# First-tile queries centred on TensorE, and four of six flags summed by VectorE

### What is the reference?

```python
x = x + xattn(layernorm(x), ctx, ctx, mask)       # causal, key mask, softmax, scale 1/16
x = x + ffn(layernorm(x), ...)
# ffn: h = silu(x W1 * s1) * (x W2 * s2); h = gelu(h H1 * t1); h = gelu(h H2 * t2); h W3 * s3
# widths 256 -> 1024 -> 1024 -> 1024 -> 256, all float32
```

### What was edited?

The raw columns of the first tile's queries are loaded as well (`first_cols`, 256 KB for each sequence), and the centred, scaled and turned queries come from products of these columns with two constant matrices: `minus_mean` (every element -SCALE/EMB) and `own_minus_mean` (the same plus SCALE on the diagonal). The transposes, the deviations and their engines' copies go. The first loads are issued in another order and the values in two halves. The order of TensorE's steps in the first attention changes, and 14 instead of 18 idle products run at the start. Flags GATE_UP_A and HID1A are still summed by TensorE; GATE_UP_B, HID1B, HID1C and LAST are made by VectorE alone (maximum over the columns, 32 x 32 block turn, three copies to partition 0, maximum of 128). The splits of segments around the inner flag products go.

```diff
+            load_first_rows(0)
+            load_first_cols(0)
+            load_first_keys(0)
+            load_first_rows(1)
+            load_first_cols(1)
             sp.wait_ge(x_loaded[0], 16)
-            load_values(0)
+            load_first_values(0)
+            load_first_keys(1)
+            load_first_values(1)
             load_raw(0)
             load_raw(1)
             stage(RAW)
...
-            first_deviation(0)
-            first_deviation(1)
-            first_queries(0)
-            first_deviation(2)
-            first_queries(1)
-            first_queries(2)
+            first_queries(0, 0)
+            first_queries(0, 1)
             first_exponentials(0)
+            first_queries(1, 0)
             first_exponentials(1)
+            first_queries(1, 1)
+            first_evacuate_probs(1)
             first_exponentials(2)
-            first_evacuate_probs(1)
             first_evacuate_probs(2)
             first_exponentials(3)
             test_piece(0)
...
             def take_flag(flag):
+                first, end = FLAG_PIECES[flag]
+                nth = 1 if flag == GATE_UP_B else flag - 1
+                dve.wait_ge(low_summed, end)
+                dve.wait_ge(flag_cleared, 1)
+                nc.vector.tensor_reduce(flag_cols[:, 0:1], low_sums[:, first:end], axis=AXIS.X, op=ALU.max
+                                        ).then_inc(flag_reduced, 1)
+                dve.wait_ge(flag_reduced, nth)
+                nc.vector.transpose(flag_turned[:, 0:BLOCK], flag_cols[:]).then_inc(flag_blocked, 1)
+                dve.wait_ge(flag_blocked, nth)
+                for q in range(1, BLOCKS):
+                    nc.vector.tensor_copy(flag_turned[0:1, q * BLOCK:(q + 1) * BLOCK],
+                                          flag_turned[q * BLOCK:q * BLOCK + 1, 0:BLOCK]).then_inc(flag_gathered, 1)
+                dve.wait_ge(flag_gathered, (BLOCKS - 1) * nth)
+                nc.vector.tensor_reduce(seg_flags[0:1, flag:flag + 1], flag_turned[0:1], axis=AXIS.X, op=ALU.max
                                         ).then_inc(flag_ready, 1)
...
-                        for flag, step in ((HID1B, (0, 0)), (HID1C, (0, 5)), (LAST, (1, 3))):
+                        for flag, step in ((HID1B, (0, 0)), (HID1C, (0, 4)), (LAST, (1, 2))):
...
-                hid1(HID1A, 0)
-                hid1(HID1A, 1, inner=HID1B)
-                hid1(HID1B, 2, 3, 4)
-                hid1(HID1B, 5, inner=HID1C)
-                hid1(HID1C, 6, 7)
+                hid1(HID1A, 0, 1)
+                hid1(HID1B, *range(2, 6))
+                segment(HID1C, across_layers)
+                segment(LAST, all_tested)
...
+            def first_centre(b, c):
+                pe.wait_ge(first_cols_in[b], 16)
+                if b == 1:
+                    pe.wait_ge(first_q[0], c + 1)
+                for k in range(EC):
+                    ins = nc.tensor.matmul(first_centre_bank[c][:, 0:SEQ], own_minus_mean if k == c else minus_mean,
+                                           first_cols[:, b, k], start=(k == 0), stop=(k == EC - 1))
+                ins.then_inc(first_centred, 1)
...
-            stay_busy(18)
+            stay_busy(14)
+            pe.wait_ge(own_minus_mean_made, 1)
+            first_centre(0, 0)
+            first_centre(0, 1)
             pe.wait_ge(ident_made, 1)
             pe.wait_ge(first_consts, 3)
-            first_turn(0)
             first_mask_in(0)
-            first_turn(1)
             first_score(0)
-            first_turn(2)
-            first_turn(3)
             first_score(1)
+            first_centre(1, 0)
+            first_turn_probs(0)
             first_mask_in(1)
-            first_turn_probs(0)
+            first_centre(1, 1)
+            first_turn_probs(1)
+            first_attend(0)
             first_score(2)
             first_score(3)
-            first_turn_probs(1)
-            pe.wait_ge(ctx_rows_in, 16)
-            first_attend(0)
+            first_attend(1)
             first_turn_probs(2)
-            first_attend(1)
             first_attend(2)
             first_turn_probs(3)
             stay_busy(9)
```

More of the change, by code:

```diff
@@ L96, in xattn_ffn @@
         seg_flags = sb("seg_flags", [P, len(FLAG_PIECES)])
-        flag_out = sb("flag_out", [P, 2])
+        flag_cols = sb("flag_cols", [P, BLOCK])
+        flag_turned = sb("flag_turned", [P, BLOCKS * BLOCK])
         ones = sb("ones", [P, P])
@@ L122, in xattn_ffn @@
         xn_first = act32[:, 0:2].rearrange("p n (r d) -> p (n r) d", d=EMB)
+        first_cols = act32[:, 0:2].rearrange("p b (c t) -> p b c t", c=EC)
+        minus_mean = x_attn[:, 0, 0:P]
+        own_minus_mean = x_attn[:, 0, P:2 * P]
         raw_pieces = [gate[:].rearrange("p n t -> p (n t)"), residual[:].rearrange("p r d -> p (r d)"),
@@ L139, in xattn_ffn @@
         first_bank = [ring[0], ring[1], att[0], att[1]]
-        first_turn_bank = [ring[3], ring[2], ring[3], ring[2]]
+        first_centre_bank = [ring[3], ring[2]]
         staged = [sem(f"staged{n}") for n in range(PIECES // 2)]
@@ L162, in xattn_ffn @@
         flag_ready = sem("flag_ready")
+        flag_cleared = sem("flag_cleared")
+        flag_reduced = sem("flag_reduced")
+        flag_blocked = sem("flag_blocked")
+        flag_gathered = sem("flag_gathered")
         low_summed = sem("low_summed")
@@ L195, in xattn_ffn @@
         first_rstd = sem("first_rstd")
-        first_dev = [sem(f"first_dev{r}") for r in range(ROWS)]
-        first_turned = sem("first_turned")
-        first_q = [sem(f"first_q{r}") for r in range(ROWS)]
+        first_cols_in = [sem(f"first_cols_in{b}") for b in range(PAIR)]
+        first_values_in = [sem(f"first_values_in{b}") for b in range(PAIR)]
+        minus_mean_made = sem("minus_mean_made")
+        own_minus_mean_made = sem("own_minus_mean_made")
+        first_centred = sem("first_centred")
+        first_q = [sem(f"first_q{b}") for b in range(PAIR)]
         first_scores = [sem(f"first_scores{r}") for r in range(ROWS)]
@@ L218, in xattn_ffn, with summed_bank @@
         down_mm = sem("down_mm")
-        def flag_bank(flag):
+        def summed_bank(flag):
             first, end = FLAG_PIECES[flag]
[L223 to L227, removed]
+            return (ring[4] if flag == GATE_UP_A else att[0])[:, 0:end - first]
         def probs_cols(r):
@@ L311, in load_raw, with load_first_rows, load_first_cols, load_first_keys @@
                 sp.dma_start(raw_pieces[n], weights_d[n]).then_inc(raw_in[n], 16)
-            load_queries(0)
-            load_keys(0)
+            def load_first_rows(b):
+                sp.dma_start(x_in[:, 2 * b:2 * b + 2], x[0, b]).then_inc(x_loaded[b], 16)
+            def load_first_cols(b):
+                sp.dma_start(first_cols[:, b], x_cols_d[0, b]).then_inc(first_cols_in[b], 16)
+            def load_first_keys(b):
+                sp.dma_start(ctx_cols[:, b], ctx_cols_d[0, b]).then_inc(ctx_cols_in[b], 16)
+            def load_first_values(b):
+                rows = slice(2 * b, 2 * b + 2)
+                sp.dma_start(ctx_rows[:, rows], ctx_rows_d[0][:, rows]).then_inc(first_values_in[b], 16)
+            load_first_rows(0)
[3 more added lines that the diff above has]
+            load_first_cols(1)
             sp.wait_ge(x_loaded[0], 16)
-            load_values(0)
+            load_first_values(0)
+            load_first_keys(1)
+            load_first_values(1)
             load_raw(0)
@@ L478, in spread_means, with first_queries @@
                               ).then_inc(mean_loaded, 16)
[L480 to L492, removed]
+            def first_queries(b, c):
+                act.wait_ge(first_centred, EC * b + c + 1)
+                nc.scalar.activation(q_cols[:, b, c], first_centre_bank[c][:, 0:SEQ], ACT.Copy
+                                     ).then_inc(first_q[b], 1)
             def first_exponentials(r):
@@ L732, in first_moments_of @@
                 nc.vector.bn_aggr(out=mean_var[:, r], in_=stats[:, r]).then_inc(first_moments, 1)
[L734 to L746, removed]
             def first_max(r):
@@ L799, in first_split, with take_summed_flag @@
                                         xn_hi[:, :, toks].bitcast(F32), op=ALU.subtract).then_inc(xn_split, 1)
+            def take_summed_flag(flag):
+                dve.wait_ge(flag_mm, 1 if flag == GATE_UP_A else 2)
+                nc.vector.tensor_reduce(seg_flags[0:1, flag:flag + 1], summed_bank(flag)[0:1], axis=AXIS.X, op=ALU.add
+                                        ).then_inc(flag_ready, 1)
             def take_flag(flag):
-                dve.wait_ge(flag_mm, flag + 1)
-                nc.vector.tensor_reduce(seg_flags[0:1, flag:flag + 1], flag_bank(flag)[0:1], axis=AXIS.X, op=ALU.add
+                first, end = FLAG_PIECES[flag]
[12 more added lines that the diff above has]
+                nc.vector.tensor_reduce(seg_flags[0:1, flag:flag + 1], flag_turned[0:1], axis=AXIS.X, op=ALU.max
```

(46 more changed lines are left out.)

### Where does the old version spend its time?

One profiled execution on the slowest core, in us unless ns is written; L12 is line 12 of the kernel. 1 busy time (PEld: TensorE's weight loads), 2 busy tenths in 40 slices (PEclk: granted clock), 3 DMA queues, 4 the chain that ended last, 5 costly groups with the idle time before them and its releaser, 6 DMA issues.

```text
span 361.8 us, 4628 instructions
## 1 busy us (share of the span) xinstructions
PE 356.6 (99%) x1746; PEld 300.9 (83%) x1746; DVE 181.8 (50%) x402; ACT 147.6 (41%) x247; POOL 35.8 (10%) x59
## 2 busy tenths in 40 slices
PE   8999999999999999999999999999999999999996
PEld 7888787888898888888898888888889888888886
DVE  3859326435648764338345845335626662323233
ACT  4789953761136622521143641621123652212120
POOL 7450103100100220001000050001000000000000
PEclk9999999999999999999999999999999999999999
DMA  7799989969269000210833010030411000000001
GB/s 253 276 380 416 408 316 377 432 153 356 59 136 350 12 29 0 67 22 11 206 108 112 3 29 0 21 68 0 94 23 47 14 1 0 2 0 0 2 0 62
DMA packets 39569, 43.82 MB, mean 121 GB/s; under 512 B 23746, under 2 KB 32068, under 8 KB 39364
## 3 DMA queue, kind: packets, MB, share of 16 engines
q1 hardware_dynamic: 38672, 42.62, 35.2%
q10 hardware_dynamic: 868, 0.80, 0.8%
HBM read 38.55 MB, written 16.39 MB: 152 GB/s over the span
## 4 chain that ended last, share of the span: by engine, by line
PE 98%; DVE 0%; ACT 0%; issue 0%
PE ring L1025 65%; PE ring L997 16%; PE ring L1044 8%; PE att L957 2%; PE att L969 2%; PE ring L1134 2%; PE ring L1180 0%; PE ring L1143 0%; PE att L1161 0%; PE ring L1161 0%; ACT act L569 0%; PE ring L1188 0%; PE att L1188 0%; PE att L1063 0%; PE ring L1151 0%
## 5 line engine op out<-in xcount | busy, mean ns | idle before, releaser
L1025 PE MATMUL ring<-h_hi,weights 128*128 128x512 f32 x512 | 201.2, 393 | 0.8 <-ACT act L569 0.8
L1025 PE MATMUL ring<-h_lo,weights 128*128 128x512 f32 x512 | 199.6, 390 | 0.0
L1025 PEld LDWEIGHTS ring<-h_hi,weights 128*128 128x128 f32 x512 | 96.1, 188 | 22.0 <-ACT act L569 1.2
L1025 PEld LDWEIGHTS ring<-h_lo,weights 128*128 128x128 f32 x512 | 96.2, 188 | 19.7
L569 ACT ACTIVATE act<-ring,scales 128x512 f32<-128x512 f32 x64 | 44.1, 688 | 155.7 <-PE ring L1025 155.5
L838 DVE CAST h_hi<-act 128x512 fp32r<-128x512 f32 x64 | 27.5, 429 | 123.1 <-ACT act L569 123.0
L722 DVE TENSOR_TENSOR h_lo<-act,h_hi 128x512 fp32r<-128x512 f32 x96 | 66.5, 693 | 2.3
L997 PE MATMUL ring<-xn_hi,weights 128*128 128x512 f32 (+1 forms) x140 | 51.6, 375 | 0.2 <-DVE xn_lo L798 0.2
L997 PE MATMUL ring<-xn_lo,weights 128*128 128x512 f32 (+1 forms) x140 | 51.2, 372 | 0.0
L549 ACT ACTIVATE gate<-ring,scales 128x512 f32<-128x512 f32 x32 | 22.0, 688 | 26.3 <-PE ring L997 26.3
L1044 PE MATMUL ring<-weights,h_lo 128*128 128x256 f32 x128 | 30.9, 283 | 0.0
(11 more groups left out here) (125 smaller groups left out, 215.2 us busy)
## 6 DMA issues: line engine op xcount, KB each, us to landing
weights<-weights_staged SPq DMA_DIRECT2D x11, 1024.0 KB, 8.8
x_in<-in_x SPq DMA_DIRECT2D x8, 256.0 KB, 4.6
ctx_cols<-in_ctx_cols SPq DMA_DIRECT2D x8, 256.0 KB, 5.4
ctx_rows<-in_ctx_rows SPq DMA_DIRECT2D x4, 512.0 KB, 6.9
out_dram<-residual SPq DMA_DIRECT2D x16, 128.0 KB, 2.0
turned<-in_x_cols SPq DMA_DIRECT2D x3, 512.0 KB, 8.4
xn_blocks<-work SPq DMA_DIRECT2D x3, 512.0 KB, 3.2
turned<-xn_blocks SPq DMA_DIRECT2D x12, 128.0 KB, 2.8
```

Of the source, the lines that this page charges most:

```text
L1025: ins = nc.tensor.matmul(bank[:], w, part[:, k].bitcast(dt), start=(k == 0 and part is h_hi[src]), stop=(k == HC - 1 and part is h_lo[src]))
```

### How fast was the old version?

| quantity | value |
|---|---|
| median of three runs | 363.42 us (362.03 to 363.5) |
| profiled execution | 363.59 us |
| span of its trace | 361.8 us |
| TensorE busy | 356.6 us (99%) |
| VectorE busy | 181.8 us (50%) |
| ScalarE busy | 147.6 us (41%) |
| DMA share, 17.10 to 34.06 us | 1.03 |
| DMA share, 34.06 to 65.02 us | 0.96 |
| DMA share, 82.00 to 361.80 us | 0.21 |

### What did the forecast say?

TensorE, busy for 99% of the span, was taken to bound the kernel. About 1.8 us later scores, less 0.9 for flag products, 0.1 for branches and 0.3 for a wait, gave 0.5 us more: 363.9 us, within 362.2 to 365.4.

### Faster or slower?

Change in run time: +0.66%.

| kernel | median of its runs | ratio to the kernel before, 95% interval |
|---|---|---|
| before | 363.5 us (361.86 to 365.17) | |
| after | 365.95 us (364.75 to 367.61) | 1.0066 [1.0035, 1.0098] |

The change makes the kernel 2.4 us slower (1.3 to 3.6 us by the interval). The profiled execution of the kernel after took 364.92 us (span 363.0 us), against 363.59 us (span 361.8 us) before. That is a difference of 1.3 us, at the lower end of the interval.

The account below looks back on a forecast made before the run.

Parts of the forecast that it names:

- That the last scores set the start of the feed-forward part: First attention, first tile: the end of the scores at 11.14 us sets the pace; the first gate product starts six microseconds later.
- The size of the delay: First attention: last scores, and with them the first gate product, come about 1.8 us later (1.8 + 0.3 + 0.65 - 0.94).
- 1.8 for more products: First attention: centring both sequences takes 3.5 us of float32 products, where four transposes of 0.42 us took 1.7.
- 0.3 for their slow part: First centring products on TensorE still run at the slow pace of the idle products, some 0.3 us more.
- 0.65 for a turn and an attention that now stand ahead: First tile: the turn of the second probabilities and the first attention, about 0.65 us, precede the last scores.
- 0.94 for four idle products fewer: Start of the kernel: four idle products fewer let TensorE begin 0.94 us earlier (4 x 0.234).
- The gain in the hidden layers: First tile's hidden layer: savings of 0.9 us for flag products, perhaps 0.1 for merged branches, 0.3 for a flag wait.
- 0.9 for four flag products: Hidden layer: a flag product costs 0.22 us on TensorE; four are removed, saving 0.9 us.
- 0.1 for branches: Hidden layer: merged branches give perhaps 0.1 us.
- 0.3 for a wait on a flag: The 0.9 us wait at 57.48 us: VectorE takes its flag a step earlier, behind later weights; 0.3 us back.
- The rival named for a slower end: Weight loads released by late scores shift two microseconds, lengthening that flag's wait by 1 us or more; slower by over 0.5%: 0.14.

### Why was the prediction too low?

The forecast was 0.5 us slower, 363.9 us with 365.4 as its upper end; the kernel took 365.95. The main cause of the outcome is that the centring puts 3.7 us of float32 products on TensorE, where the transposes took 1.35, and 0.65 us of other steps, ahead of the last scores of the first attention, behind which the first gate product starts: that product moved from 17.14 to 19.87 us, and with the centring part of the change alone the kernel took 366.43 us against 363.62.

**That the last scores set the start of the feed-forward part** held in the traces. The first gate product followed them by 6.00 us before and by 6.20 us after, and when half of the centring products were left out, the scores and the gate product both came 1.3 us earlier, though all loads stayed. The median of that run, 365.08 us, fell by 0.9 us, which its interval does not set apart from the kernel after.

**The size of the delay was the step that failed.** It was put at 1.8 us (1.8 for more products, 0.3 for their slow part, 0.65 for a turn and an attention that now stand ahead, less 0.94 for four idle products fewer) and measured 2.73 us:

- The credit of 0.94 us for fewer idle products was wrong. In the profiled execution the centring began only 0.48 us earlier than the first transpose had, 4.90 against 5.38 us, because its columns landed at 4.76 us. In the three other kernels with the same start and the whole centring it began at 4.5 us, but ran at a slow pace for a part of the way, took 2.33, 2.71 and 3.13 us in place of 1.96, and ended no earlier: at 6.86, 7.24 and 7.65 us against 6.86. The earlier start bought nothing in any of them.
- The four transposes that went had cost 0.42 + 0.40 + 0.53 = 1.35 us, not 4 x 0.42 = 1.7: the last two stood in one piece. The chain of the kernel before:

```profile
5.38 0.42 PE ring L1143 x2
...
6.78 0.40 PE ring L1143 x2
...
7.63 0.53 PE ring L1143 x4
```

- The centring itself took 1.96 + 0.86 + 0.92 = 3.74 us, near the 3.5 + 0.3 that were counted. So it replaced the transposes at a price of 2.39 us, not 2.1.
- The 0.65 us for the turn and the attention came as computed (0.22 + 0.43). The last scores also took 1.46 us instead of 1.31, the scores of the first sequence 1.42 instead of 1.31, and the steps behind them 0.2 us more, while the first mask products took 0.29 us less. With these, 2.39 + 0.65 - 0.48 + 0.15 + 0.11 + 0.20 - 0.29 = 2.73 us.

**The gain in the hidden layers was put too high, and one cost did not stand in the sum.** Expected were 1.3 us: 0.9 for four flag products, 0.1 for branches, 0.3 for a wait on a flag. With the flag part alone the kernel took 362.73 against 363.62 us, 0.9 us less. That is what the flag products alone were to give. The 0.9 us of idle time ahead of the seventh hidden chunk, the first behind the fifth flag, seen in the trace of the kernel before, do not show in its median: with that wait removed it took 362.96 us against 363.12, by an interval that reaches from 1.0 us less to 0.6 more. With the flag part alone the wait was still there in the trace, and longer (1.32 us). And the second flag, made by VectorE, ran while GpSimd was casting weights. In the kernel after its three copies took 2.18 us in place of 0.57, VectorE's next gate product came late, and TensorE stood for 0.54 us. With the flag part alone the copies took 0.76 us, and with half of the centring 1.42 us, both without that wait of TensorE. So it comes and goes with the casts that happen to run beside the copies, and what it costs in the median was not measured.

**The sum.** Centring +2.8 us and flags -0.9 us, each alone, make 1.9 us; together 2.4 us were measured, with an interval of 1.3 to 3.6. The two agree within the noise.

**The rival named for a slower end** gave a time of 366.0 us. It is close to what was measured, but that is luck: its mechanism, late weights behind the late scores that hold up a flag, is not the main cause. In the profiled execution of the kernel after the chunk behind that flag did not wait, and with the flag freed of the late weights in both kernels, the distance between them stayed at 2.4 us. The wait itself is real in kernels close to this one: it was 1.22 us with the last scores put first and 1.18 us with half of the centring.

Open: the executions of the kernel after spread by 2.9 us, and its profiled one is near the lower end. In the traces of kernels with the same start the first centring ended at 6.86 us twice, at 7.24 and at 7.65, which would fit a part of it, as would the wait for late weights; that either makes the spread was not shown. No run has the new loads and their order without the centring products, so what these add to the 2.8 us of the centring part is not known.

### What carries over to other kernels?

Before work is moved onto the engine that bounds the kernel, list what stands ahead of the step on which all others wait, and price each piece from the chain rather than by count times mean. Taking away filler products need not hand over the time that they took: here the real products in their place found the same slow pace or waited for their data. Count a gap in one trace as a cost only when removing it moves the median; a small edit that frees the gap in both kernels is a cheap test.

### What did the runs show of the hardware?

**Small copies on VectorE wait for GpSimd's casts.** The twelve copies of the four flags that VectorE makes in the kernel after, by tile (ns of the shortest, median and longest):

```profile
L820 DVE COPY flag_turned<-flag_turned x12: 169/172/955, 24.3 to 80.3; 1x32 f32<-1x32 f32 x12
```

A copy of 32 elements takes 0.17 us where GpSimd is idle and up to 0.955 us beside its casts of 1.04 us each. The two long copies of the second flag ended at 25.48 and 26.47 us, each 0.03 to 0.04 us behind the end of a cast (24.41 + 1.04 and 25.39 + 1.04). The turn (0.21 us each time) and the reduction behind the copies (0.27 us) did not stretch. The Trainium skill, "SBUF — State Buffer", section "Who interferes with whom", says that VectorE's copies can enter a mode with two ports, which they hold or wait for as a whole against GpSimd, while its reductions never contend; the trace agrees, with 0.955 against 0.17 us for the copies.

**TensorE's pace changed at different moments under the same instructions.** The idle products at the start stand 0.234 us apart, those behind the attention 0.12 us (nine in 1.07 us), so the first run at half the pace. After the same 14 idle products, the first centring's weight loads took 186 to 190 ns throughout in the kernel after, and mostly 335 ns in two others, where the four products lasted 2.71 and 3.13 us instead of 1.96: by that spacing the lower level of 1.2 GHz for much of the stretch, not that of 2.4 GHz. In a third the loads took 190 ns from 5.6 us on. The granted clock in the profile's rows stands at 1.00 from the start, which is the upper level. The Trainium skill, "TensorE: Matmul & The Clock Gate", section "Seeing it yourself", warns that such clock records can be unreliable. The spacing of the products agrees with that warning here.
